# Third layer of a graph network: edge records of 64 numbers, one-hot rows compared in the second loop, scaling moved to VectorE

## The chip, the cores and the metric

The kernel runs on one core of a Trainium2 chip. Its engines are TensorE (PE, with its weight loads as PEld), VectorE (DVE), ScalarE (ACT), GpSimd (POOL) and SyncE (SP, which here only issues transfers). The metric is the device time of one execution in microseconds, as the median of several.

## The reference

Four message-passing layers over 6250 nodes and 206250 edges (sorted by target node), each followed by a residual and a layer norm. All layers keep 64 numbers per node. The change is in the third layer:

```python
def _mlp(h, W, b, gamma, beta):
    h = h @ W + b
    mu = jnp.mean(h, axis=0)
    var = jnp.var(h, axis=0)
    h = (h - mu) * jax.lax.rsqrt(var + EPS) * gamma + beta
    return h * jax.nn.sigmoid(h)
row, col = (edge_index[0], edge_index[1])
msg = _mlp(jnp.concatenate([x[row], edge_attr], axis=1), W1, b1, g1, be1)
sums = jax.ops.segment_sum(msg, col, num_segments=N)
cnt = jax.ops.segment_sum(jnp.ones((msg.shape[0],), msg.dtype), col, num_segments=N)
agg = sums / jnp.maximum(cnt, 1.0)[:, None]
return _mlp(jnp.concatenate([x, agg], axis=1), W2, b2, g2, be2)
```

The mean and variance of the first `_mlp` run over all edges. So every edge's `h` must exist before any edge can be normalised.

## The kernel before

Edges are worked in 403 groups of 512 (`GE`), a group being four columns (`SUB`) of 128 edges. Since edges are sorted by target, the targets of one group lie in a window of 24 nodes (`W`). A sum over targets is then a matmul of the messages of 128 edges (the stationary operand, 128x64) with a one-hot matrix of 128x24, whose entry is 1 where the edge's target, counted from the window's start (`rel`), equals the column number (`iota_w`).

The third layer has two loops over the edges:

- **The first loop** (prefix `e1_`, lines 1406 to 1621). For each group GpSimd gathers four times 128 rows of the node table (L180), TensorE multiplies the edge attributes (L1521), VectorE adds the two into `h` (L1580), and ScalarE and VectorE keep sums and sums of squares (L1550, L1584, L1587). VectorE also writes the group's one-hot rows behind the 256 values of `h` (L1575). SyncE stores the record of 4 x (64 + 24) numbers for each of 128 partitions to the DRAM tensor `h_edges` (L1489).
- **The second loop** (prefix `e2_`, lines 1623 to 1770) works on pairs of groups, 202 of them, the last holding one group. SyncE reads a pair's records (L1657) into one of 8 slots (`SLOTS_H`) as soon as the pair 8 before has been summed. GpSimd multiplies the values by `bn_scale`, one instruction a group (L1676). VectorE adds `bn_shift` to the pair in one instruction of 512 numbers a partition (L1701). ScalarE takes Silu of it into `msg` (L1745). TensorE does 16 matmuls (L1767), 8 a group, and VectorE adds each group's 64x24 result to `acc` at the window's start (L1715), which it first loads into registers (L1709).

The order within the second loop is set by semaphores and by VectorE's program: in step p it loads the two window starts, waits until pair p is summed, adds group 0, shifts pair p+2, and adds group 1. `hs` has 4 buffers, `msg` 2, and the PSUM result 2. GpSimd may scale pair p once the message of pair p-4 is made; ScalarE may make message p once pair p-2 is summed; TensorE may start pair p once the adds of pair p-2 are done. The loops of all engines are unrolled by 8 pairs (`TURN`); ScalarE's holds one load of its function table each turn.

Of the kernel before, what the change touches and what calls it, by code (L numbers as in the profile page):

```python
def build(nc, P, out, E):
# [19 lines left out]
    W = 24  # L21
# [8 lines left out]
    REC = D + W  # L30
# [48 lines left out]
    with whole:  # L79
# [5 lines left out]
        iota_w = sb("iota_w", [128, SUB, W])  # L85
# [98 lines left out]
        with ExitStack() as c:  # L184
# [55 lines left out]
            def _(pool):  # L240
# [5 lines left out]
                pool.iota(iota_w[:, :, :], pattern=[[0, SUB], [1, W]], base=0, channel_multiplier=0,  # L246
# [173 lines left out]
        with ExitStack() as c:  # L420
# [130 lines left out]
            def _(dve):  # L551
# [10 lines left out]
                def windows():  # L562
# [6 lines left out]
                    def combine(i, k):  # L569
                        i, k, g = slot(i, k)  # L570
                        nc.vector.tensor_tensor(comb[:, k, :, D:COMB], iota_w[:, :, :],
# [831 lines left out]
        with ExitStack() as c:  # L1403
# [158 lines left out]
            def _(dve):  # L1562
# [7 lines left out]
                def step(i, k, turning):  # L1570
                    g = i * RING + k
                    turn, m = quarter(i, k)
                    if not isinstance(turn, int) or turn > 0:
                        dve.wait_ge(s_out[m], turn * 16)
                    nc.vector.tensor_tensor(h[:, m, SUB * D:].rearrange("p (s w) -> p s w", s=SUB), iota_w[:, :, :],  # L1575
                                            bc_last(rel[:, bass.ds(g, 1), :].rearrange("p a s -> p (a s)"), W), ALU.is_equal)
# [46 lines left out]
        with ExitStack() as c:  # L1623
            PAIRS, TURN, SLOTS_H = (NG + 1) // 2, 8, 8
# [4 lines left out]
            hs = sb("e2_hs", [128, 4, 2 * SUB, D], ctx=c)  # L1629
            msg = sb("e2_msg", [128, 2, 2 * SUB, D], ctx=c)  # L1630
# [13 lines left out]

            @block.sync
            def _(sp):
# [3 lines left out]
                def windows():  # L1650
                    def step(i, k):
# [5 lines left out]
                        sp.dma_start(h[:, k, 0:n, :], h_edges[bass.ds(p * 2, n)].rearrange("q p r -> p q r")).then_inc(s_h[k], 16)  # L1657
# [3 lines left out]

            @block.gpsimd
            def _(pool):
                def general():
                    pool.sem_inc(scaled, 1)

                def windows():
                    pool.sem_inc(scaled, CR)

                    def step(i, k):  # L1670
                        p = i * TURN + k
                        n = groups_of(p)
                        pool.wait_ge(s_h[k], (i + 1) * 16)
                        pool.wait_ge(message, done(p - 4))
                        for q in range(n):
                            last = nc.gpsimd.tensor_tensor(hs[:, k % 4, q * SUB:(q + 1) * SUB], values(k, q), scale_bc, ALU.mult)  # L1676
                        last.then_inc(scaled, 1)
                    rounds(pool, step, PAIRS, TURN)

                by_flag(pool, general, windows)  # L1680

            @block.vector
            def _(dve):
                def general():
# [5 lines left out]
                    gen.vector(dve, make)  # L1690

                def windows():
                    dve.sem_inc(shifted, CR)
                    dve.sem_inc(added, 1)

                    def shift(i, k):
# [376 lines left out]
```

## Time and profile before

| | |
|---|---|
| median of 3 runs | 5583.12 us (5573.51 to 5590.11) |
| the profiled execution | 5587.96 us, its span 5586.1 us |
| first loop of the third layer | about 2752 to 4811 us of the span |
| second loop of the third layer | about 4811 to 5268 us |
| busy over the whole span | PE 71%, PEld 56%, DVE 48%, ACT 36%, POOL 62% |
| mean granted TensorE clock | 0.738 of full speed |

The profile shows one execution. A row of a group gives busy time, mean length of one instruction in ns, and the idle time of the engine just before it with what ended it. A row of the timeline gives start, duration, engine, line and operation; neighbouring instructions of one kind are merged. Instructions that an engine's sequencer handles by itself (register operations, branches) stand under names that end in q and do not count as busy.

### The profile page before, as it was taken

To read this page: it belongs to the slowest core of one execution; us is meant where nothing else is said; L and a number is where in the kernel's file an instruction comes from. 1 tells how busy PE (TensorE), PEld (TensorE's weight loads), DVE (VectorE), ACT (ScalarE), POOL (GpSimd) and SP (SyncE) were. 2 spreads that over 40 slices of the span, in tenths; PEclk is the share of its full clock that TensorE was granted. 3 is DMA by queue.
4 is the path that set the end of the run, shared out by engine and by line. 5 is a ranking of instruction groups with operands and counts; after the bars stand their busy time and mean duration, and the time that the engine had idled before them with its cause. 6 is when DMAs were issued, how large, how long until landed. Compare 5 with 4: busy or idle time off the path is not lost. (4 is left out here: it accounts for less than half of the span.)

```text
span 5586.1 us, 114369 instructions
## 1 busy us (share of the span) xinstructions
PE 3938.7 (71%) x27939; PEld 3125.8 (56%) x28140; DVE 2704.2 (48%) x10121; ACT 2030.7 (36%) x4324; POOL 3482.5 (62%) x3638
## 2 busy tenths in 40 slices
PE   5887888888887887989755555555555555488778
PEld 3555555555555553988644444444444444488678
DVE  6666766676666664333333333333333333355543
ACT  4666666666666663112111111111111111133421
POOL 6777777777777770000277777777777777688500
PEclk9999999999999995999855555555555555555589
DMA  3333333333333331878656565656566565455377
GB/s 90 99 102 99 102 99 100 101 100 101 99 101 100 99 97 56 335 282 321 219 168 168 168 168 159 176 158 175 161 170 166 167 170 157 129 167 166 103 289 287
DMA packets 744101, 863.01 MB, mean 154 GB/s; under 512 B 470730, under 2 KB 575643, under 8 KB 718651
## 3 DMA queue, kind: packets, MB, share of 16 engines
q1 hardware_dynamic: 626558, 751.31, 41.9%
q0 software_dynamic: 103168, 105.85, 9.5%
q10 hardware_dynamic: 14078, 3.21, 0.3%
q14 instruction: 272, 2.23, 0.1%
q8 instruction: 25, 0.41, 0.0%
HBM read 583.56 MB, written 276.43 MB: 154 GB/s over the span
## 5 line engine op out<-in xcount | busy, mean ns | idle before, releaser
L180 POOL DMA_INDIRECT e_rows<-tab_t,e_idx x1612 | 1551.4, 962 | 1093.4 <-DMA e_idx<-in_src_l 610.4
L180 POOL DMA_INDIRECT l_comb<-in_x_rows,l_idx x1612 | 1578.8, 979 | 518.6 <-issue 486.4
L1521 PE MATMUL e_p<-w_e1e,e_att 64*128 64x64 f32 x3224 | 785.2, 422 | 657.4 <-DVE e_h L1580 552.2
L1521 PEld LDWEIGHTS e_p<-w_e1e,e_att 64*128 64x128 f32 x3224 | 716.6, 325 | 726.5 <-issue 726.5
L1580 DVE TENSOR_TENSOR e_h<-e_p,e_rows 128x256 f32<-128x256 f32 x403 | 170.6, 423 | 1402.3 <-DMA e_rows<-tab_t,e_idx 1398.5
L1550 ACT ACTIVATE e_sq<-e_h 128x256 f32<-128x256 f32 x403 | 168.0, 417 | 1735.8 <-DVE e_h L1580 1735.8
L581 DVE TENSOR_SCALAR l_hot_key<-l_iota_k,keys 128x392 bf16<-128x392 f16 x1612 | 543.3, 337 | 0.0
L1529 PE MATMUL e_b<-ident_b,e_blk 128*128 128x128 bf16 x2401 | 294.9, 312 | 327.7 <-ACT e_turned_b L1539 327.7
L696 PE MATMUL l_ps_c<-l_hot_key,l_hot_lane 128*128 128x512 bf16 x1411 | 454.1, 393 | 79.2 <-DVE l_hot_key L581 64.5
L727 PEld LDWEIGHTS l_ps_m<-w_m,l_hid 81*128 81x128 f32 x3224 | 445.2, 203 | 77.4 <-ACT l_hid L814 28.9
L711 PE MATMUL l_ps_t<-ident,l_comb 128*88 128x128 f32 x1612 | 262.7, 287 | 286.5 <-DMA l_comb<-in_x_rows,l_idx 284.3
L727 PE MATMUL l_ps_m<-w_m,l_hid 81*128 81x128 f32 x3224 | 462.3, 290 | 0.0
L798 ACT CAST l_chunk_counts<-l_ps_c 128x784 bf16<-128x784 f32 x403 | 327.3, 812 | 370.9 <-PE l_ps_c L696 363.9
L1529 PEld LDWEIGHTS e_b<-ident_b,e_blk 128*128 128x128 bf16 x2401 | 249.6, 161 | 356.7 <-issue 350.9
L1092 PE MATMUL gs_ps<-y,gs_blocks 128*128 128x192 bf16 x4802 | 419.9, 248 | 41.6 <-DMA gs_blocks<-counts 41.3
L720 PE MATMUL l_ps_h<-l_comb_t,l_w_all 128*80 128x512 f32 x806 | 448.2, 639 | 0.0
L580 DVE TENSOR_SCALAR l_hot_lane<-l_iota_k,keys 128x128 bf16<-128x128 f16 x1612 | 432.8, 269 | 17.9 <-issue 12.8
L1092 PEld LDWEIGHTS gs_ps<-y,gs_blocks 128*128 128x128 bf16 x4802 | 407.7, 142 | 45.1 <-issue 42.0
L1767 PE MATMUL e_s<-e_h,e_msg 128*64 128x24 f32 x3224 | 368.6, 281 | 90.6 <-ACT e_msg L1745 69.6
L609 DVE TENSOR_TENSOR l_win_counts<-l_win_counts,l_chunk_counts 128x392 bf16 x1209 | 430.3, 356 | 1.7 <-DVE l_win_counts L598 0.2
L1676 POOL TENSOR_TENSOR e_hs<-e_h,bn_scale 128x256 f32<-128x256 f32 x403 | 349.9, 894 | 108.4 <-ACT e_msg L1745 81.1
L1767 PEld LDWEIGHTS e_s<-e_h,e_msg 128*64 128x64 f32 x3224 | 355.1, 225 | 104.7 <-issue 104.5
(252 smaller groups left out, 5271.8 us busy)
## 6 DMA issues: line engine op xcount, KB each, us to landing
gs_blocks<-counts SPq DMA_DIRECT2D x98, 1568.0 KB, 8.3
counts<-l_win_counts SPq DMA_DIRECT2D x403, 294.0 KB
e_blk<-counts SPq DMA_DIRECT2D x49, 1568.0 KB
turned_counts<-e_turned_b SPq DMA_DIRECT2D x49, 1568.0 KB
r_blocks<-turned_counts SPq DMA_DIRECT2D x49, 1568.0 KB, 8.4
h_edges<-e_h SPq DMA_DIRECT2D x403, 176.0 KB
e_h<-h_edges SPq DMA_DIRECT2D x201, 352.0 KB
e_att<-in_att_t SPq DMA_DIRECT2D x403, 128.0 KB, 2.7
```

The lines of the kernel that those rows point to most:

```text
L180: nc.gpsimd.indirect_dma_start(out=to[:, k, s, 0:D], out_offset=None, in_=tab, in_offset=bass.IndirectOffsetOnAxis(ap=idx[:, at:at + 1], a ...
L580: nc.vector.tensor_scalar(hot_lane[:, k % 2, s, :], iota_k[:, 0:LANES], lane, None, ALU.is_equal)
L581: last = nc.vector.tensor_scalar(hot_key[:, k % 2, s, 0:KEYS], iota_k[:, :], key, None, ALU.is_equal)
L609: nc.vector.tensor_tensor(to, to, chunk_counts[:, m, s - 1, :], ALU.add).then_inc(piled, 1)
L696: last = nc.tensor.matmul(ps_c[:, s, :], hot_lane[:, k % 2, half * 2 + s, :], hot_key[:, k % 2, half * 2 + s, :], start=True, stop=True)
L720: nc.tensor.matmul(ps_h[k % 2][0:H, :], w_all[:, k, :], comb_t[:, k, :], start=True, stop=True).then_inc(hidden, 1)
L727: last = nc.tensor.matmul(ps_m[:, s * 2 * D:(s + 1) * 2 * D], hid[0:H + 1, k % 2, s * 128:(s + 1) * 128], w_m2[:, :], start=True, stop=True)
L1092: last = nc.tensor.matmul(run.ps[k % 2][:, 0:parts], run.stationary(k, h), run.y3[:, h, 0:parts], start=h == 0, stop=not itself and h == H ...
L1521: last = nc.tensor.matmul(ps_p[k % 2][:, s * D:(s + 1) * D], att[:, k, s * LANES:(s + 1) * LANES], w_e1e[:, :], start=True, stop=True)
L1529: last = nc.tensor.transpose(ps_b[j % 2][:, n * LANES:(n + 1) * LANES], blk[:, :, j * BATCH + n], ident_b[:, :])
L1676: last = nc.gpsimd.tensor_tensor(hs[:, k % 4, q * SUB:(q + 1) * SUB], values(k, q), scale_bc, ALU.mult)
L1767: last = nc.tensor.matmul(ps_s[k % 2][0:D, q * W:(q + 1) * W], msg[:, k % 2, q * SUB + s, :], h[:, k, q, at:at + W], start=s == 0, stop=s ...
```

## The change

A record keeps only the 64 values of each edge (`REC = D`), so the first loop no longer compares and stores less. The second loop compares for the one-hot rows itself, a pair at a time (192 numbers a partition), into a ring of 8 buffers, `places`; `iota_w` is doubled for it. GpSimd's part of the second loop goes: VectorE does its two multiplications. Scaling, comparison and shift run four pairs ahead of the sums instead of two (`AHEAD`), with 8 buffers of `hs` and 4 of `msg`, and the loops are unrolled by 16 pairs instead of 8. The slots of `h` stay at 8.

```diff
-    REC = D + W
+    REC = D
...
-        iota_w = sb("iota_w", [128, SUB, W])
+        iota_w = sb("iota_w", [128, 2 * SUB, W])
...
-                    nc.vector.tensor_tensor(h[:, m, SUB * D:].rearrange("p (s w) -> p s w", s=SUB), iota_w[:, :, :],
-                                            bc_last(rel[:, bass.ds(g, 1), :].rearrange("p a s -> p (a s)"), W), ALU.is_equal)
...
-            PAIRS, TURN, SLOTS_H = (NG + 1) // 2, 8, 8
+            PAIRS, TURN, SLOTS_H, AHEAD = (NG + 1) // 2, 16, 8, 4
...
-            hs = sb("e2_hs", [128, 4, 2 * SUB, D], ctx=c)
-            msg = sb("e2_msg", [128, 2, 2 * SUB, D], ctx=c)
+            hs = sb("e2_hs", [128, 8, 2 * SUB, D], ctx=c)
+            msg = sb("e2_msg", [128, 4, 2 * SUB, D], ctx=c)
+            places = sb("e2_places", [128, 8, 2 * SUB, W], ctx=c)
...
+            def landed(i, k):
+
+                return (i * (TURN // SLOTS_H) + k // SLOTS_H + 1) * 16
...
-            @block.gpsimd
-            def _(pool):
...
-                        pool.wait_ge(s_h[k], (i + 1) * 16)
-                        pool.wait_ge(message, done(p - 4))
-                        for q in range(n):
-                            last = nc.gpsimd.tensor_tensor(hs[:, k % 4, q * SUB:(q + 1) * SUB], values(k, q), scale_bc, ALU.mult)
-                        last.then_inc(scaled, 1)
...
+                    def scale(i, k):
+                        i, k = i + k // TURN, k % TURN
+                        n = groups_of(i * TURN + k)
+                        dve.wait_ge(s_h[k % SLOTS_H], landed(i, k))
+                        for q in range(n):
+                            last = nc.vector.tensor_tensor(hs[:, k % 8, q * SUB:(q + 1) * SUB], values(k % SLOTS_H, q), scale_bc, ALU.mult)
+                        last.then_inc(scaled, 1)
 
                     def shift(i, k):
                         i, k = i + k // TURN, k % TURN
                         p = i * TURN + k
                         n = groups_of(p)
+                        nc.vector.tensor_tensor(places[:, k % 8, 0:n * SUB], iota_w[:, 0:n * SUB, :],
+                                                bc_last(rel[:, bass.ds(p * 2, n), :].rearrange("p g s -> p (g s)"), W), ALU.is_equal)
                         dve.wait_ge(scaled, done(p))
-                        nc.vector.tensor_tensor(hs[:, k % 4, 0:n * SUB], hs[:, k % 4, 0:n * SUB], shift_bc[:, 0:n * SUB], ALU.add).then_inc(shifted, 1)
-                    for k in range(2):
+                        nc.vector.tensor_tensor(hs[:, k % 8, 0:n * SUB], hs[:, k % 8, 0:n * SUB], shift_bc[:, 0:n * SUB], ALU.add).then_inc(shifted, 1)
+                    for k in range(AHEAD):
+                        scale(0, k)
                         shift(0, k)
...
                             if q == 0 and ahead:
-                                shift(i, k + 2)
+                                scale(i, k + AHEAD)
+                        if ahead:
+                            shift(i, k + AHEAD)
...
-                        act.wait_ge(summed, done(p - 2))
-                        nc.scalar.activation(msg[:, k % 2, 0:n], hs[:, k % 4, 0:n], ACT.Silu).then_inc(message, 1)
+                        act.wait_ge(summed, done(p - 4))
+                        nc.scalar.activation(msg[:, k % 4, 0:n], hs[:, k % 8, 0:n], ACT.Silu).then_inc(message, 1)
...
-                                at = SUB * D + s * W
-                                last = nc.tensor.matmul(ps_s[k % 2][0:D, q * W:(q + 1) * W], msg[:, k % 2, q * SUB + s, :], h[:, k, q, at:at + W],
+                                last = nc.tensor.matmul(ps_s[k % 2][0:D, q * W:(q + 1) * W], msg[:, k % 4, q * SUB + s, :], places[:, k % 8, q * SUB + s, :],
```

## Rows read from the trace of the kernel before

**Rows 1.** Windows: the second loop, and one turn of the first layer's big loop.

```profile
core 0: us, PE busy (x) PEld busy (x) DVE busy (x) ACT busy (x) POOL busy (x), PEclk, DMA share, GB/s
4811.00:5268.00 457.00, 368.60 (x3224) 355.12 (x3224) 226.33 (x605) 156.43 (x227) 349.91 (x403) 0.50 0.55 159
1530.30:1570.88 40.58, 33.25 (x221) 21.18 (x225) 28.16 (x120) 26.73 (x56) 30.82 (x33) 0.96 0.37 101
```

**Rows 2.** Groups by line in the second loop, shapes kept apart (4811 to 5268).

```profile
L1767 PE MATMUL e_s<-e_h,e_msg 128*64 128x24 f32 x3224 | 368.6, 281 | 90.6 <-ACT e_msg L1745 69.6 <-DVE acc L1715 11.1
...
L1676 POOL TENSOR_TENSOR e_hs<-e_h,bn_scale 128x256 f32<-128x256 f32 x403 | 349.9, 894 | 108.4 <-ACT e_msg L1745 81.1 <-issue 27.3
L1701 DVE TENSOR_TENSOR e_hs<-e_hs,bn_shift 128x512 f32<-128x512 f32 x201 | 186.0, 925 | 19.1 <-POOL e_hs L1676 19.1
L1745 ACT ACTIVATE e_msg<-e_hs 128x512 f32<-128x512 f32 x201 | 123.9, 628 | 241.8 <-DVE e_hs L1701 241.6
...
L1745 ACT ACT_TABLE_LOAD x25 | 32.1, 1283 | 56.3 <-DVE e_hs L1701 56.3
```

**Rows 3.** Waits in the second loop, longest in total first.

```profile
ACT e_msg L1745 <- DVE e_hs L1701: 242.5, 153, 3.2
DVE acc L1715 <- PE e_s L1767: 209.6, 201, 2.5
```

**Rows 4.** Timeline of the second loop: start, duration, engine, line.

```profile
5002.27 0.99 DVE L1701 TENSOR_TENSOR e_hs<-e_hs,bn_shift 128x512 f32<-128x512 f32 x1
...
5003.36 1.28 ACT L1745 ACT_TABLE_LOAD   x1 [1.45 <-DVE e_hs L1701]
...
5005.43 3.58 PE L1767 MATMUL e_s<-e_h,e_msg 128*64 128x24 f32 x32 [1.50 <-ACT e_msg L1745]
...
5007.52 0.17 DVE L1715 TENSOR_TENSOR acc<-acc,e_s 64x24 f32 x1 [2.38 <-PE e_s L1767]
```

**Rows 5.** Groups by line in the first loop (2755 to 4810).

```profile
L180 POOL DMA_INDIRECT e_rows<-tab_t,e_idx x1612 | 1551.4, 962 | 1093.4 <-DMA e_idx<-in_src_l 610.4 <-issue 483.0
...
L1575 DVE TENSOR_TENSOR e_h<-iota_w,rel 128x96 f32<-128x96 f32 x403 | 97.6, 242 | 0.0
```

**Rows 6.** Timeline of the last pairs of the second loop, POOL already done.

```profile
5257.99 8.02 PE L1767 MATMUL e_s<-e_h,e_msg 128*64 128x24 f32 x72 [0.21 <-ACT e_msg L1745]
...
5261.80 0.68 DVE L1701 TENSOR_TENSOR e_hs<-e_hs,bn_shift 128x512 f32<-128x512 f32 x1
5262.40 0.17 DVE L1715 TENSOR_TENSOR acc<-acc,e_s 64x24 f32 x1
...
5266.15 0.17 DVE L1715 TENSOR_TENSOR acc<-acc,e_s 64x24 f32 x1 [0.38 <-PE e_s L1767]
```

**Rows 7.** Timeline of VectorE in the first loop.

```profile
3505.66 0.42 DVE L1587 TENSOR_TENSOR e_sum_h<-e_sum_h,e_h 128x256 f32<-128x256 f32 x1
3506.00 0.25 DVE L1575 TENSOR_TENSOR e_h<-iota_w,rel 128x96 f32<-128x96 f32 x1
```

**Rows 8.** One line's instructions, VectorE's queue: L1709 (register load).

```profile
L1709 DVEq TENSOR_LOAD <-base x202: 315/528/543, 4831.4 to 5265.6; - x101
```

**Rows 9.** Page, part 6: issues, KB each, median us from issue to landing.

```profile
e_att<-in_att_t SPq DMA_DIRECT2D x403, 128.0 KB, 2.7
```

**Rows 10.** Timeline of the start of the second loop.

```profile
4814.32 20.88 SPq L1657 DMA_DIRECT2D e_h<-h_edges  x9
4827.94 7.76 POOL L1676 TENSOR_TENSOR e_hs<-e_h,bn_scale 128x256 f32<-128x256 f32 x10 [26.97 <-issue]
...
4832.75 2.51 PE L1767 MATMUL e_s<-e_h,e_msg 128*64 128x24 f32 x22 [25.97 <-ACT e_msg L1745]
4834.85 0.17 DVE L1715 TENSOR_TENSOR acc<-acc,e_s 64x24 f32 x1 [2.46 <-PE e_s L1767]
```

**Rows 11.** One line's instructions, GpSimd's queue: L1674, the wait for the transfer.

```profile
L1674 POOLq FUSED_REGOPS  x25: 43/43/53, 4819.4 to 5236.5; - x25
```

**Rows 12.** DMA queues in one turn of the first layer's big loop: packets, MB, share.

```profile
q14 instruction: 5, 0.04, 0.3%
```

More of the change, by code:

```diff
@@ L245, in _ @@
                                    base=0, pattern=[[-1, 128]], channel_multiplier=1).then_inc(consts, 1)
-                pool.iota(iota_w[:, :, :], pattern=[[0, SUB], [1, W]], base=0, channel_multiplier=0,
+                pool.iota(iota_w[:, :, :], pattern=[[0, 2 * SUB], [1, W]], base=0, channel_multiplier=0,
                           allow_small_or_imprecise_dtypes=True).then_inc(consts, 1)
@@ L570, in combine @@
                         i, k, g = slot(i, k)
-                        nc.vector.tensor_tensor(comb[:, k, :, D:COMB], iota_w[:, :, :],
+                        nc.vector.tensor_tensor(comb[:, k, :, D:COMB], iota_w[:, 0:SUB, :],
                                                 bc_last(rel[:, bass.ds(g, 1), :].rearrange("p a s -> p (a s)"), W), ALU.is_equal).then_inc(combined, 1)
@@ L1656, in step @@
                         n = groups_of(p)
-                        sp.dma_start(h[:, k, 0:n, :], h_edges[bass.ds(p * 2, n)].rearrange("q p r -> p q r")).then_inc(s_h[k], 16)
+                        sp.dma_start(h[:, k % SLOTS_H, 0:n, :], h_edges[bass.ds(p * 2, n)].rearrange("q p r -> p q r")).then_inc(s_h[k % SLOTS_H], 16)
                     peeled(sp, step, PAIRS, TURN)
                 by_flag(sp, general, windows)
-            @block.gpsimd
-            def _(pool):
[L1664 to L1672, printed above, removed]
-                        pool.wait_ge(s_h[k], (i + 1) * 16)
-                        pool.wait_ge(message, done(p - 4))
-                        for q in range(n):
-                            last = nc.gpsimd.tensor_tensor(hs[:, k % 4, q * SUB:(q + 1) * SUB], values(k, q), scale_bc, ALU.mult)
-                        last.then_inc(scaled, 1)
-                    rounds(pool, step, PAIRS, TURN)
-                by_flag(pool, general, windows)
             @block.vector
@@ L1692, in windows @@
                 def windows():
-                    dve.sem_inc(shifted, CR)
+                    for s_ in (scaled, shifted):
+                        dve.sem_inc(s_, CR)
                     dve.sem_inc(added, 1)
+                    def scale(i, k):
[5 more added lines that the diff above has]
+                        last.then_inc(scaled, 1)
                     def shift(i, k):
@@ L1707, in step @@
                         n = groups_of(p)
-                        ahead = not isinstance(i, int) or p + 2 < PAIRS
+                        ahead = not isinstance(i, int) or p + AHEAD < PAIRS
                         _, starts = nc.values_load_multi_w_load_instructions(
@@ L1717, in step @@
                             if q == 0 and ahead:
-                                shift(i, k + 2)
-                    turns = (PAIRS - 3) // TURN
+                                scale(i, k + AHEAD)
+                        if ahead:
+                            shift(i, k + AHEAD)
+                    turns = (PAIRS - 1 - AHEAD) // TURN
                     with dve.Fori(0, turns) as i:
```

## The prediction

> **What bounds the kernel now.** I read the stretches that the change touches first (the windows), then the groups of instructions by line in each, then the waits, then the timeline of a few pairs.
>
> The first loop is GpSimd's. Its 1612 gathers take 0.962 us each, and 483.0 us over 1612, or 0.30 us, lie between two of them with nothing to wait for [rows 5]. 1612 x 1.262 = 2034 us of the 2056 us from 2755 to 4811. VectorE only follows.
>
> The second loop is nobody's alone: in its 457 us TensorE is busy 369, GpSimd 350, VectorE 226 and ScalarE 156 [rows 1]. The first and the last pair's first add start at 4834.85 and 5266.15 (the last row is that of the 202nd pair), so a pair takes 431.3 / 201 = 2.146 us [rows 6, 10]. TensorE by itself needs less: 72 matmuls unbroken in 8.02 us, or 1.78 us for a pair's 16 [rows 6], and the two pairs after a stall take 3.58 us, 1.79 each [rows 4]. What is missing is told by the waits: ScalarE waits 242.5 us for the shift, VectorE's add waits 209.6 us for the sums [rows 3]. That is a ring: sums of p, shift of p+2, Silu of p+2, sums of p+2. Two things feed it. The shift takes 0.925 us in the mean [rows 2], but 0.68 us when GpSimd has finished [rows 6]: the two engines slow each other. And each turn of 8 pairs holds a table load of 1.283 us on ScalarE, 25 in all [rows 2]; behind one, TensorE stands 1.50 us and the next add 2.38 us [rows 4].
>
> **The change, part by part.**
>
> *First loop.* VectorE loses 403 comparisons of 0.242 us [rows 5]. They cost nothing now, since the engine has time left and the gathers set the pace; I take 0. Each group's store shrinks by 48 KB, 27%. Were all of the 22 us that GpSimd's sum leaves (2056 - 2034) owed to busy transfers, they could come back; a loss has no source, as nothing is added there. 0, with 22 us as the far bound of a gain.
>
> *What VectorE has to do per pair in the second loop.* An operation of 256 numbers lasts 0.42 us and the next starts 0.34 us after it; the comparison of 96 behind it lasts 0.25 [rows 7]. A shift of 512 lasts 0.68, the next operation starts 0.60 us after it [rows 6]. So one followed by another costs its length less 0.08. Per pair:
> - two multiplications of 256: 2 x 0.34 = 0.68. The shape is in the trace for other lines, and the broadcast operand is that of the shift;
> - the comparison, 192 numbers: between 0.25 (96) and 0.42 (256), by the slope of 1.06 ns a number 0.35, less 0.08 = 0.27;
> - the shift without GpSimd beside it: 0.60;
> - two adds of 24 at 0.17 - 0.08: 0.18, taken as 0.20.
>
> Sum 1.75 us. It is the floor on this engine, and just under TensorE's 1.78.
>
> *The sequencer of VectorE.* The register load of the window starts takes 0.528 us, a register operation beside it 0.075 [rows 8]. Today they lie in the engine's wait. In the new step the queue stands before the shift until the second multiplication has signalled: 0.10 + 0.34 + 0.42 = 0.86 us after the first add. Then come the shift's dispatch, the register operation, the load, and the wait and address of the next add: 0.60 us from rows, and perhaps 0.3 to 0.4 for the small operations and the gaps between them that I have no row for (an estimate). That gives 1.8 to 1.9 us, while the engine still has add, comparison and shift to do. So the load is nearly covered, not quite. If the queue could dispatch the shift only when the engine reached it, at 0.10 + 0.68 + 0.10 + 0.27 = 1.15 us, the same tail gives 2.1 to 2.2. I take 1.85, by the nearer arithmetic, plus 0.3 us a turn for the branch (an estimate), 0.02 a pair: 1.87 us, ends 1.78 (TensorE) and 2.2.
>
> *The ring.* TensorE may start p+2 once the second add of p is done, about 1.0 us into step p; its sums are wanted at the start of step p+2, 3.7 us into step p. They need 1.8 us and a handover, or twice 1.8 if the pair before is still running, so TensorE keeps up with little to spare. Shift and Silu now stand four pairs ahead and leave the ring. The table load, 1.283 + 0.628 us [rows 2] every 16 pairs, is shorter than the three pairs of messages in stock: 0, where it is some 1.5 us a turn now [rows 4]. Without that stock it would cost 12 x 1.5 = 18 us.
>
> *Transfers.* SyncE asks for the records of p+8 when p is summed, VectorE wants them in step p+4, 4 x 1.87 = 7.5 us later. 128 KB land in 2.7 us [rows 9], the pair's records are 256 KB now where they were 352, and DMA is 55% busy [rows 1]. Hidden; late they would be only if landing took more than 7.5 us, and VectorE's scale with the second add, the shift and the next sum behind it would then stand.
>
> *The start.* SyncE issues at 4814.32, GpSimd's queue has passed its wait for the first records at 4819.4 [rows 10, 11], but the first multiplication starts at 4827.94, idle before it with no releaser shown but issue [rows 10]. TensorE starts at 4832.75. VectorE has no such start in the trace: scale, comparison and shift from 4819.4 in 1.6 us, then table load and Silu 1.9, so TensorE starts near 4823. 10 us gained; if the 8.5 us belong to the transfers after all, 1 to 2.
>
> *The sum.* VectorE begins at 4819.4, does four pairs ahead of its first step in 4 x 1.55 = 6.2 us, then 198 steps at 1.87 = 370.3, then the last four pairs at TensorE's pace, some 6 us: last add at 5201.9 instead of 5266.15. That is 64 us less: 54 from the pace, 10 from the start. What follows the loop waits for its last add and is unchanged. The profiled execution took 5587.96 us, so 5524; it lies 4.8 us over the median of the runs, and against that I forecast 5519 us.
>
> **Rivals.**
>
> *TensorE loses its instructions each turn.* Its loop body grows from 256 weight loads and matmuls to 512. The first layer's loop has 221 + 225 = 446 a turn [rows 1], and its turn goes with five instruction packets [rows 12], so a body of that size is fetched anew. What stalls that brings I see nowhere in the rows at hand. Priced by a transfer's 2.7 us [rows 9], up to 12 turns x 2.7 = 32 us, or the same from small losses in handing the sums between two engines whose paces are so close: pace 2.0, gain 38, 5545. By the Trainium skill (Runtime: NRT & Kernel Launch, Instruction fetch mechanics), a taken branch to a target outside the engine's small instruction window must fetch it before execution goes on. That speaks for this rival; no row here shows a matmul waiting for it.
>
> *The load is not covered.* The 2.2 us above: 201 x 0.054 = 11 us lost, 10 gained at the start: 5584, no change. For it: each step has one load of 0.528 us and a wait in the queue ahead of it. Against it: in today's timeline the add after a shift of 0.68 starts 0.60 us after it, though the queue works on the next load meanwhile.
>
> *VectorE end to end (slower).* If waits between its operations make each cost its full length, and the tail of the queue 0.18 more, a pair costs 2 x 0.17 + 2 x 0.42 + 0.35 + 0.68 + 0.18 = 2.39 us: 201 x 0.244 = 49 lost, 10 gained, 5622. It decides from 2.28 us a pair. For it: most of these operations signal or follow a semaphore. Against it: [rows 7], where the same overlap holds across semaphores.
>
> *TensorE at 2.4 GHz.* Its clock is at half, 1.2 GHz, all through the loop [rows 1], also about the 8 us unbroken. If the denser matmuls raise it, TensorE's 1.78 becomes about 0.9 and VectorE's floor of 1.75 is met at best: 5519 - 198 x 0.12 = 5495. [...]
>
> **How the numbers follow.** Forecast (pace 1.78 to 1.95) 0.62; pace near 2.0 to 2.1 with stalls 0.20; clock raised 0.05; load uncovered 0.07; end to end 0.06. 0.3% of the time, 17 us, is about what a measurement tells from no change. Faster: 0.62 + 0.20 + 0.05 = 0.87; same 0.07; slower 0.06. The range leaves out the last two cases and the worst of the second: low 5495 (the floor of VectorE or TensorE), high 5556 (pace 2.05: 64 - 36 = 28 us gained, 5555).
>
> **What would show it.** The first adds 1.85 to 1.9 us apart instead of 2.146; shift 0.69 us; multiplications 0.42; comparison 0.35; first matmul of the loop 8 us after the first issue, not 18; 13 or so table loads, and TensorE not idle behind them; VectorE's busy time near 202 x 2.22 = 448 us, overlaps counted twice, in a loop of about 390; the first loop still 2056 us. Wrong it would be if VectorE idles after the shift while its queue loads, if TensorE idles once a turn for nothing shown, or if the first records land later than 4819.4.

## The result, and the profile after

The changed kernel takes 5488.89 us (median of 4 runs, 5480.7 to 5495.61) against 5581.4 us for the kernel before beside it: ratio 0.9833, 95% interval 0.9813 to 0.9853, so 92.5 us less. The forecast was 64 us less, 5519 us, with 5495 as the low end: the direction and the main place (the second loop) were right, the size was not, and the result lies 6 us below the range.

Between the two profiled executions (spans 5586.1 and 5487.5 us) the 98.6 us divide so, from the timelines:

| stretch | before | after | less | forecast |
|---|---|---|---|---|
| start to the first gather of the first loop | 2754.5 | 2752.4 | 2.1 | 0 |
| first to last gather of the first loop | 2045.5 | 2031.5 | 14.0 | 0 |
| last gather to SyncE's first issue of the second loop | 14.3 | 14.5 | -0.2 | 0 |
| first issue to first add of the second loop | 20.5 | 10.0 | 10.5 | 10 |
| first to last first-of-pair add (201 intervals) | 431.3 | 359.1 | 72.2 | 54 |
| last add to the end | 319.9 | 320.0 | -0.1 | 0 |

The runs below show which of these differences come again: 72.2 us of the loop, 10.5 of its start and 5.2 of the 14.0 in the first loop, together 88 of the 92.5 us. The other 4 to 5 us are within what executions of one kernel differ by (15 us among the four of the changed kernel).

A pair takes 359.1 / 201 = 1.787 us in the mean, where the forecast had 1.87. The windows of the second loop after, without its start and end (columns as in [rows 1]):

```profile
core 0: us, PE busy (x) PEld busy (x) DVE busy (x) ACT busy (x) POOL busy (x), PEclk, DMA share, GB/s
4830.00:5150.00 320.00, 315.21 (x2852) 311.54 (x2851) 313.39 (x1070) 125.25 (x190) 0.00 (x0) 0.50 0.51 146
```

TensorE and VectorE are both busy 98% of the 320 us, GpSimd not at all, and the granted clock stays at half, 1.2 GHz. The groups by line, to be held against [rows 2]:

```profile
L1763 PE MATMUL e_s<-e_places,e_msg 128*64 128x24 f32 x3224 | 356.4, 281 | 20.3 <-ACT e_msg L1742 15.1 <-DVE acc L1710 5.2
...
L1685 DVE TENSOR_TENSOR e_hs<-e_h,bn_scale 128x256 f32<-128x256 f32 x403 | 150.7, 412 | 7.4 <-DMA e_h<-h_edges 7.2 <-issue 0.2
L1695 DVE TENSOR_TENSOR e_hs<-e_hs,bn_shift 128x512 f32<-128x512 f32 x201 | 135.7, 675 | 0.0
...
L1692 DVE TENSOR_TENSOR e_places<-iota_w,rel 128x192 f32<-128x192 f32 x201 | 68.8, 342 | 0.0
L1710 DVE TENSOR_TENSOR acc<-acc,e_s 64x24 f32 x403 | 66.7, 166 | 10.6 <-issue 5.3 <-PE e_s L1763 3.1
L1742 ACT ACT_TABLE_LOAD x12 | 15.4, 1283 | 24.1 <-DVE e_hs L1695 24.1
```

The shift takes 0.675 us in the mean where it took 0.925, and GpSimd no longer runs beside it; a multiplication takes 0.412, a comparison 0.342, an add 0.166. The forecast used 0.68, 0.42, 0.35 and 0.17. Of ScalarE's table loads 12 are left, and TensorE's idle time in the loop is 20.3 us, 15.1 of them its first wait; it was 90.6, its first wait (26.0 us) among them.

One step of VectorE, from the add that opens a pair to the next such add:

```profile
5000.85 0.16 DVE L1710 TENSOR_TENSOR acc<-acc,e_s 64x24 f32 x1
5000.94 0.74 DVE L1685 TENSOR_TENSOR e_hs<-e_h,bn_scale 128x256 f32<-128x256 f32 x2
...
5001.61 0.16 DVE L1710 TENSOR_TENSOR acc<-acc,e_s 64x24 f32 x1
5001.70 0.34 DVE L1692 TENSOR_TENSOR e_places<-iota_w,rel 128x192 f32<-128x192 f32 x1
5001.97 0.67 DVE L1695 TENSOR_TENSOR e_hs<-e_hs,bn_shift 128x512 f32<-128x512 f32 x1
5002.57 0.16 DVE L1710 TENSOR_TENSOR acc<-acc,e_s 64x24 f32 x1
```

No operation waits: 5000.85 to 5002.57 is 1.72 us a pair. The register load that step makes, by its line's instructions in that stretch:

```profile
L1704 DVEq TENSOR_LOAD <-base x1: 529/529/529, 5001.8 to 5001.8; - x1
```

It runs in VectorE's queue from 5001.8 for 0.529 us. The shift itself starts at 5001.97 only. So the queue dispatches the shift and goes on to the load ahead of the shift's start, and the next add comes 0.24 us after the load's end. Two small operations of the queue fill these 0.24 us, and the add starts 0.06 us after the second of them ends, so the queue and the shift let it in at nearly the same moment.

The start of the second loop, against [rows 10]:

```profile
4798.39 31.57 SPq L1660 DMA_DIRECT2D e_h<-h_edges  x21
4801.91 0.76 DVE L1685 TENSOR_TENSOR e_hs<-e_h,bn_scale 128x256 f32<-128x256 f32 x2 [7.21 <-DMA e_h<-h_edges]
...
4803.65 1.28 ACT L1742 ACT_TABLE_LOAD   x1 [10.83 <-DVE e_hs L1695]
...
4805.72 3.58 PE L1763 MATMUL e_s<-e_places,e_msg 128*64 128x24 f32 x32 [15.08 <-ACT e_msg L1742]
...
4808.38 0.17 DVE L1710 TENSOR_TENSOR acc<-acc,e_s 64x24 f32 x1 [0.22 <-issue]
```

VectorE multiplies 3.5 us after SyncE's first issue, where GpSimd began 13.6 us after it; TensorE starts 7.3 us after it instead of 18.4.

### The profile page after: what moved, and what is told of

It reads as the page before. It is cut to its first block and busy times, and to the rows that moved or that the text cites. A ratio compares the mean times of both kernels' runs of the same rounds, so it can differ in the third digit from the quotient of the medians.

```text
span 5487.5 us, 113469 instructions
## 1 busy us (share of the span) xinstructions
PE 3917.1 (71%) x27939; PEld 3116.3 (57%) x28140; DVE 2765.0 (50%) x10323; ACT 2016.5 (37%) x4311; POOL 3108.9 (57%) x3235
## 5 line engine op out<-in xcount | busy, mean ns | idle before, releaser
L1763 PE MATMUL e_s<-e_places,e_msg 128*64 128x24 f32 x3224 | 356.4, 281 | 20.3 <-ACT e_msg L1742 15.1
L1763 PEld LDWEIGHTS e_s<-e_places,e_msg 128*64 128x64 f32 x3224 | 352.2, 224 | 25.1 <-issue 22.3
L711 PEld LDWEIGHTS l_ps_t<-ident,l_comb 128*88 128x88 f32 x1612 | 158.4, 125 | 363.3 <-DMA l_comb<-in_x_rows,l_idx 346.7
```

Of the source, the lines that this page charges most:

```text
L711: last = nc.tensor.transpose(ps_t[k % 2][0:COMB, s * 128:(s + 1) * 128], comb[:, k, s, :], ident[:, :])
L1763: last = nc.tensor.matmul(ps_s[k % 2][0:D, q * W:(q + 1) * W], msg[:, k % 4, q * SUB + s, :], places[:, k % 8, q * SUB + s, :], start=s == ...
```

## The experiments

Paces are those between the first and the last pair's first add, as above; "between turns" is the usual interval inside a turn. Times with an interval are medians of 4 timed runs or more, on one chip with the kernel before; times without one are of a single run, which is used for its trace above all. Chips differ (the kernel before had medians of 5573.1 us beside the run without the comparison, 5591.9 beside the one with the filler, and 5571.9 beside the kernel after run again), so paces and stretches are compared across chips, and times on one chip only. In the code cuts ... stands for lines left out.

### What sets the pace: queue, operations or TensorE

**The load twice, second not used.**

```diff
+                        nc.values_load_multi_w_load_instructions(base[0:1, bass.ds(p * 2, n)], ...)
                         dve.wait_ge(summed, done(p))
```

> The kernel after, with a second, unused load of the window starts in each step of VectorE's queue. The changed kernel paces at 1.787 us a pair over the 201 intervals between first and last first add (the first add at 4808.38, the last at 5167.50), where the forecast had 1.87, because it took the queue (wait for the scale, then shift, load, next add) to need 1.85. Theory A (the queue needs close to 1.75 and only its small operations were over-counted): a second load of 0.53 us and about 0.1 of register work shows nearly whole, pace 2.2 to 2.4, second loop some 100 us longer. Theory B (the queue runs far ahead and no load of this length reaches the path): pace stays within 0.03 of 1.787.

The trace holds 202 loads, as many as the kernel after: what nobody used was not built. The run tells nothing of the queue; it is the kernel after once more, pace 1.786 us, 5493.5 us.

**The load twice, both used.**

```diff
+                        _, again = nc.values_load_multi_w_load_instructions(base[0:1, bass.ds(p * 2, n)], ...)
+                        starts = [*starts[:1], *again[1:]]
                         dve.wait_ge(summed, done(p))
```

> The kernel after, with the window starts loaded twice a step, one value used of each load. (The second load of the earlier run was not used and left no instruction in the trace: 202 loads there as in the kernel after, so that run was the kernel after once more.) Between turns the kernel after paces at 1.72 us; its trace has the load start 0.16 us before the shift does and the next add 0.24 us after the load's end, just when the shift lets it in. Theory A (the queue's path equals the operations' sum): 0.53 us and its register work show nearly whole, 2.25 to 2.4 us. Theory B (slack in the queue): under 1.9.

Pace 2.340 us, 2.30 between turns, 5601.8 us in one run. VectorE's timeline:

```profile
5002.91 0.67 DVE L1695 TENSOR_TENSOR e_hs<-e_hs,bn_shift 128x512 f32<-128x512 f32 x1
5004.21 0.17 DVE L1714 TENSOR_TENSOR acc<-acc,e_s 64x24 f32 x1 [0.63 <-issue]
```

The shift starts at 5002.91 and the next add 1.30 us later instead of 0.60; VectorE stands idle for 0.63 us of it, waiting for its own queue ("issue"). The step is 2.30 - 1.72 = 0.58 us longer, which is the second load (0.53 us) and most of its register work. So the queue has next to no slack: its path is as long as the operations' sum. Theory A holds.

**Without the comparison.**

```diff
-                        nc.vector.tensor_tensor(places[:, k % 8, 0:n * SUB], ...)
...
+                for k in range(8):
+                    nc.vector.tensor_tensor(places[:, k, 0:2 * SUB], ...)
```

> Leaves out the comparison of each pair in the second loop (eight pairs' one-hot rows are made once ahead of it and used for all), so the sums are those of wrong columns. It takes 0.27 us of VectorE's 1.75 away. If VectorE's operations alone set the pace, it falls to what TensorE can do, 1.71 to 1.78. If the queue's path sets it (the comparison lies beside it, not on it), it stays at 1.787. If it falls well below 1.70, TensorE's own need was taken too high.

The buffers are filled once, ahead of the loop, so the rows are those of the first pairs throughout. Pace 1.794 us, 1.75 between turns; 5486.7 us in one run. Though 0.27 us of VectorE's operations are gone, nothing is gained. VectorE's waits from 4830 to 5100:

```profile
DVE acc L1711 <- issue: 34.3, 150, 0.7
```

150 adds now wait 34.3 us for their own queue ("issue"), 0.23 each in the mean and 0.18 in an ordinary step, and none waits for TensorE's sums. The comparison is free, since it lies beside the queue's path. That path is 0.91 us in this kernel from the second multiplication's end to the next add, against 0.89 in the kernel after, which is why the step is even 0.03 us longer.

**Half the matmuls.**

```diff
-                            for s in range(SUB):
+                            for s in range(SUB // 2):
...
```

> Leaves out half of the matmuls of the second loop (two of four columns of each group), so half of the edges are not summed. TensorE's need falls from 1.75 to about 0.9 us a pair. If VectorE's operations set the pace it stays at 1.75 to 1.79; if TensorE does, it falls to VectorE's next limit, below 1.72. With the run without the comparison this tells whether the two engines tie.

Pace 1.779 us, 1.72 between turns, as in the kernel after; 5485.9 us in one run. The waits from 4830 to 5100:

```profile
PE e_s L1763 <- DVE acc L1710: 116.9, 150, 1.3
DVE acc L1710 <- PE e_s L1763: 4.3, 10, 0.5
```

TensorE waits 116.9 us for adds and VectorE next to nothing for sums. TensorE does not set the pace of the kernel after.

**One multiplication of 512 numbers a pair.** It shortens the queue's path and the operations' sum together.

```diff
-                        for q in range(n):
-                            last = nc.vector.tensor_tensor(hs[:, k % 8, q * SUB:(q + 1) * SUB], values(k % SLOTS_H, q), scale_bc, ALU.mult)
...
+                        both = h[:, k % SLOTS_H, 0:n, :].rearrange("p q (s f) -> p (q s) f", f=D)
+                        nc.vector.tensor_tensor(hs[:, k % 8, 0:n * SUB], both, bn_scale[:, :].unsqueeze(1).to_broadcast([128, n * SUB, D]), ALU.mult).then_inc(scaled, 1)
```

> The kernel after with one multiplication of 512 numbers a pair instead of two of 256. It takes 0.08 us of VectorE's 1.72 and the same of the queue's path; TensorE alone paces at 1.71 (the last four pairs of the loop). If all three tie, as the runs without the comparison (1.75 between turns) and with half the matmuls (1.72) say, the pace stays within 0.02 of 1.787 and the time within 5 us of the kernel after. If TensorE has slack it falls to 1.71 in the mean, 15 us less.

> The kernel with one multiplication a pair once more, beside the kernel after. Its pace was 1.73 against 1.787, so 11 us less than the kernel after, if nothing else moves. The expectation ahead of its first run, no gain, would be borne out by a difference under 5 us.

Pace 1.730 us both times, 11.4 us less over 201 pairs. A window of its second loop (columns as in [rows 1]):

```profile
4830.00:5150.00 320.00, 318.45 (x2950) 317.27 (x2949) 313.80 (x922) 128.84 (x195) 0.00 (x0) 0.50 0.51 151
```

TensorE is busy 318.45 of 320 us: now it is the bound, at 1.71 us a pair. The first run gave 5486.45 us, ratio to before 0.9804 (0.9786 to 0.9823); the second 5476.9 us, 0.9817 (0.9798 to 0.9836), beside the kernel after at 5491.6 us, 0.9844 (0.9824 to 0.9863). The medians differ by 14.7 us, the traces' loops by 11.4; the intervals of the two ratios overlap, so the traces carry this claim. The expectation of no gain is not borne out, nor the full 15 us. Between turns TensorE's 1.71 us is only 0.01 below the 1.72 of the kernel after. What is gained besides is the turn's delay: behind a turn VectorE now runs at 1.66 us a pair until it has caught up with TensorE, so a turn of 16 pairs takes 27.80 us instead of 28.72.

**A filler for TensorE's clock,** on top of the last.

```diff
+                        nc.tensor.matmul(ps_f[:, 0:2 * COLS], ident_b[:, :], y3[0][:, 0:2, 0:COLS], start=True, stop=True)
...
```

> As the run with one multiplication, with a bf16 matmul of 384 columns more per pair whose result nobody reads. TensorE's clock stands at 1.2 GHz all through the second loop though it is 98% busy. If the filler brings the clock to 2.4 GHz, the pair's 16 matmuls take about 0.9 us and the filler 0.2, and the pace is VectorE's 1.64 and the turn's 1.0 us: 1.70, some 15 to 18 us less than the kernel after. If the clock stays, TensorE needs 1.71 + 0.33 = 2.04: 50 us more.

Pace 2.262 us; 5590.99 us, ratio 1.0002 (0.9992 to 1.0012). Its window of the same 320 us:

```profile
4830.00:5150.00 320.00, 320.00 (x2401) 266.20 (x2401) 245.97 (x707) 100.39 (x151) 0.00 (x0) 0.50 0.39 116
```

TensorE is busy without a gap and its clock stays at 0.50, that is 1.2 GHz. The filler costs 2.26 - 1.71 = 0.55 us a pair, not the 0.33 that I had put down.

### Depth or move

**The kernel after, scale back on GpSimd.**

```diff
+            @block.gpsimd
+            ...
-                            if q == 0 and ahead:
-                                scale(i, k + AHEAD)
```

GpSimd's part is that of the kernel before, on 8 buffers and so up to 8 pairs ahead.

> The kernel after with one part undone: the two multiplications of a pair are GpSimd's again, up to eight pairs ahead; the comparison, the shift and all depths stay. VectorE then has 1.07 us of work a pair if alone, GpSimd 2 x 0.69 alone and 2 x 0.89 as in the kernel before. If the two engines slow each other as before, GpSimd needs 1.8 to 2.3 us a pair and sets a pace of 1.9 to 2.2, and the start is 8.5 us later: 30 to 90 us slower than the kernel after. If the gain came from depth and turn length alone, the pace is TensorE's, 1.75 to 1.80, and only the start's 8 to 9 us are lost.

5517.3 us, ratio 0.9895 (0.9872 to 0.9918), pace 1.924 us, first issue to first add 16.3 us instead of 10.0: by the traces 28 us more in the loop and 6 at its start. Groups of its second loop:

```profile
L1680 POOL TENSOR_TENSOR e_hs<-e_h,bn_scale 128x256 f32<-128x256 f32 x403 | 389.5, 1004 | 21.5 <-issue 21.5
...
L1707 DVE TENSOR_TENSOR e_hs<-e_hs,bn_shift 128x512 f32<-128x512 f32 x201 | 243.1, 1210 | 8.3 <-POOL e_hs L1680 8.3
...
L1704 DVE TENSOR_TENSOR e_places<-iota_w,rel 128x192 f32<-128x192 f32 x201 | 87.1, 433 | 4.6 <-issue 4.4
```

GpSimd needs 2 x 1.004 us a pair, the shift 1.210 instead of 0.675, the comparison 0.433 instead of 0.342. The two engines slow each other more than in the kernel before. Only a part of that can be the comparison's, which has come to stand beside GpSimd: the next run, with the same depths and no comparison in this loop, has 0.947 and 1.109 us, where the kernel before had 0.894 and 0.925.

**The kernel before, with only the depths and turns of the kernel after.**

```diff
-            PAIRS, TURN, SLOTS_H = (NG + 1) // 2, 8, 8
-            hs = sb("e2_hs", [128, 4, 2 * SUB, D], ctx=c)
-            msg = sb("e2_msg", [128, 2, 2 * SUB, D], ctx=c)
+            PAIRS, TURN, SLOTS_H, AHEAD = (NG + 1) // 2, 16, 8, 4
+            hs = sb("e2_hs", [128, 8, 2 * SUB, D], ctx=c)
+            msg = sb("e2_msg", [128, 4, 2 * SUB, D], ctx=c)
...
-                                shift(i, k + 2)
+                                shift(i, k + AHEAD)
...
```

> The kernel before with the depths and turns of the kernel after, and nothing else: four pairs ahead, 8 buffers of hs, 4 of msg, turns of 16; the records keep their 88 numbers, GpSimd still scales. The kernel after with the scale back on GpSimd paced at 1.92. Theory A (depth is most of the gain, contention of the two engines the rest): pace 1.82 to 1.95, the loop's part of the gain 40 to 65 of its 72 us, start as before. Theory B (moving the scale is what pays): pace 2.05 to 2.15.

5506.2 us, ratio 0.9877 (0.9861 to 0.9894), pace 1.816 us. So 201 x (2.146 - 1.816) = 66 us of the loop's 72 come from depth and longer turns alone, without moving anything; this run does not part the two. Groups from 4830 to 5170:

```profile
L1772 PE MATMUL e_s<-e_h,e_msg 128*64 128x24 f32 x2992 | 340.2, 281 | 0.2
L1681 POOL TENSOR_TENSOR e_hs<-e_h,bn_scale 128x256 f32<-128x256 f32 x374 | 340.3, 947 | 0.0
...
L1706 DVE TENSOR_TENSOR e_hs<-e_hs,bn_shift 128x512 f32<-128x512 f32 x187 | 207.3, 1109 | 0.1
```

A step of VectorE:

```profile
5001.02 0.17 DVE L1720 TENSOR_TENSOR acc<-acc,e_s 64x24 f32 x1 [0.51 <-PE e_s L1772]
5001.13 1.11 DVE L1706 TENSOR_TENSOR e_hs<-e_hs,bn_shift 128x512 f32<-128x512 f32 x1
5002.16 0.16 DVE L1720 TENSOR_TENSOR acc<-acc,e_s 64x24 f32 x1
```

GpSimd has no idle time left: 2 x 0.947 us, less the overlap of neighbouring operations, is the pace. But a ring is at its limit as well. The messages are ready 3.3 us before TensorE starts on them, and yet VectorE's first add waits 0.51 us a pair for its sums, because TensorE starts each pair 0.24 us after VectorE's second add of two pairs before, and that add stands behind a shift that takes 1.11 us beside GpSimd. Which of the two would hold the pace alone, this run does not show; both come from GpSimd and VectorE working side by side.

The move to VectorE adds 201 x (1.816 - 1.787) = 6 us and, at the start, from 17.2 us to 10.0, another 7; the other 3 us of the start's gain (20.5 to 17.2) came with the depths, without the move. On one chip, the kernel after is 14.6 us below this one (5491.6).

**The kernel after, depth undone.**

```diff
-            PAIRS, TURN, SLOTS_H, AHEAD = (NG + 1) // 2, 16, 8, 4
+            PAIRS, TURN, SLOTS_H, AHEAD = (NG + 1) // 2, 16, 8, 2
...
-                        act.wait_ge(summed, done(p - 4))
+                        act.wait_ge(summed, done(p - 2))
```

> The kernel after with depth undone: two pairs ahead, two message buffers; VectorE still does all, turns of 16. If the depth matters only for the table load, it costs 1.5 us in 12 turns, 18 us, pace 1.88. If the ring binds as in the kernel before (sums 1.95, add and scale 0.9, comparison and shift 0.95, Silu 0.75: 4.5 us for two pairs), pace 2.2 to 2.3 and some 90 us more, so that the move to VectorE alone would have been worth nothing.

Pace 2.422 us, 5632.7 us in one run, above the kernel before (5591.9 on that chip). Waits from 4830 to 5100:

```profile
ACT e_msg L1742 <- DVE e_hs L1695: 175.8, 98, 3.6
...
DVE acc L1710 <- PE e_s L1763: 67.5, 55, 2.4
PE e_s L1763 <- ACT e_msg L1742: 62.8, 52, 2.4
```

The ring of [rows 3] is back, and longer by the work that VectorE now does within it: the pace is above the 2.2 to 2.3 us expected. Intervals alternate between 1.86 and 2.84 us, with one of 4.22 a turn. The move without the depth, even with the longer turns, makes the kernel slower; depth is what makes it harmless.

**Turns of 8.**

```diff
-            PAIRS, TURN, SLOTS_H, AHEAD = (NG + 1) // 2, 16, 8, 4
+            PAIRS, TURN, SLOTS_H, AHEAD = (NG + 1) // 2, 8, 8, 4
```

> The kernel after with turns of 8 pairs instead of 16. In the kernel after a turn costs 1.0 us beside 16 x 1.72: 0.5 at VectorE's branch, the rest just before and after it. If the turn's cost is the branch's, 12 or 13 turns more add 12 us, pace 1.85. If the table loads, twice as many, reach the path in spite of four messages in stock, another 1 to 1.5 us each, 12 to 18 us more.

Pace 1.840 us, 5504.4 us in one run: 201 x 0.053 = 10.7 us more for 12 turns more of VectorE's loop (24 instead of 12), 0.9 us each. In the trace a turn of 8 takes 14.81 us, 1.05 over 8 x 1.72; the interval with the branch has 0.5 of that, the first intervals behind it the rest. Twice the table loads bring nothing beyond the turn's own cost, so four messages in stock hide them.

### The first loop

**Comparison put back; stores of 88 numbers put back; both.**

```diff
+                    nc.vector.tensor_tensor(unused[:, m], iota_w[:, 0:SUB, :], bc_last(rel[:, bass.ds(g, 1), :].rearrange("p a s -> p (a s)"), W), ALU.is_equal)
                     dve.wait_ge(product, done(g))
```

```diff
-    h_edges = dram("h_edges", (NG, LANES, SUB * REC))
+    h_edges = dram("h_edges", (NG, LANES, SUB * COMB))
...
-            h = sb("e1_h", [128, 4, SUB * REC], ctx=c)
+            h = sb("e1_h", [128, 4, SUB * COMB], ctx=c)
...
```

> The kernel after, with the comparison put back into the first loop (written to a tile of its own that nobody reads); the stores stay 128 KB a group. From the first gather to the last, the first loop takes 2045.5 us in the kernel before and 2031.5 in the kernel after (2031 to 2034 in four other kernels with the new first loop); the forecast had no change. Theory A (VectorE's comparison, 403 of them, slows GpSimd's gathers): 2043 to 2047. Theory B (the 48 KB a group of stores did, by way of the transfers): stays at 2030 to 2034. The second loop is as in the kernel after.

> The kernel after, with the first loop storing records of 88 numbers again, the last 24 of each left at zero; no comparison there. The second loop reads the 64 values only. Theory B (bytes stored): first loop 2043 to 2047 us. Theory A (comparison): 2030 to 2034.

> The kernel after with both put back in the first loop, comparison into the record and the wide store. Both theories: 2045 us, as in the kernel before. If it stays near 2032, neither the comparison nor the bytes made the 14 us, and the place of the tiles or chance did.

**The two kernels once more.**

> The kernel after once more, on the chip of the three others. Loop pace 1.787, first loop from its second gather to its last 2030 us.

> The kernel before once more. Its profile had the first gather of the first loop last 6.44 us (beside VectorE's clearing of acc, 5.30 us, that had begun 0.03 us earlier) and 2038.8 us from the second gather to the last; kernels with the new first loop had 1.19 us and 2026 to 2032. If both belong to the kernel, they come again; if the 9 us between 2038.8 and 2030 are that execution's alone, it shows 2030 to 2034 now.

Single runs took 5485.2 us (comparison back), 5498.9 (wide store back), 5488.6 (both back) and 5592.4 (before again); the kernel after again took 5491.6 (ratio 0.9844, 0.9824 to 0.9863). The question is answered by the traces, split at the second gather:

| kernel | comparison in the first loop | first gather lasts | second to last gather |
|---|---|---|---|
| before; before again | yes | 6.44; 6.43 us | 2038.8; 2033.6 us |
| before, deeper | yes | 6.50 | 2032.4 |
| comparison back; both back | yes | 6.43; 6.40 | 2031.9; 2032.8 |
| after; after again | no | 1.19; 1.19 | 2030.0; 2032.0 |
| wide store back | no | 1.19 | 2031.2 |
| ten others with the first loop of after | no | 1.19 each | 2026.1 to 2032.4 |

Neither theory as stated holds. The bytes do nothing that shows (2031.2). The comparison goes with 5.2 us in one gather. Over the other 1611 the kernels with it are 1 to 3 us longer in the mean, and that is not clear of the scatter: 2031.9 to 2033.6 with it, the first execution apart, and 2026.1 to 2032.4 without it. Of the 9 us between 2038.8 and 2030.0, 5.2 belong to that one profiled execution, since the same kernel gave 2033.6 the second time, and the other 3.6 are no more than the kernels without the comparison differ among themselves. The first gather in the kernel before, again:

```profile
2756.21 5.30 DVE L1568 MEMSET acc<- 64x6296 f32 x1 [1.77 <-issue]
2756.24 6.43 POOL L180 DMA_INDIRECT e_rows<-tab_t,e_idx  x1 [602.38 <-DMA e_idx<-in_src_l]
2761.44 0.18 DVE L1575 TENSOR_TENSOR e_h<-iota_w,rel 128x96 f32<-128x96 f32 x1
```

and in the kernel after:

```profile
2752.40 1.19 POOL L180 DMA_INDIRECT e_rows<-tab_t,e_idx  x1 [596.51 <-DMA e_idx<-in_src_l]
2752.44 5.30 DVE L1568 MEMSET acc<- 64x6296 f32 x1 [1.77 <-issue]
2753.89 0.94 POOL L180 DMA_INDIRECT e_rows<-tab_t,e_idx  x1 [0.30 <-issue]
```

In both the clearing of `acc` runs beside it, and in the kernel after the first gathers pass during it at full speed. What differs is what stands behind the clearing in VectorE's queue: the comparison, an operation with two inputs in SBUF.

**The kernel before, the clearing held back.**

```diff
+                dve.wait_ge(s_rows[0], 64)
                 nc.vector.memset(acc[0:D, :], 0.0)
```

> The kernel before with VectorE's clearing of acc (5.30 us) held back until the first group's gathers have landed. In five kernels with the comparison in the first loop the first gather lasted 6.4 us, in eleven without it 1.19, and each time the clearing had begun just before it or just after it. If the clearing holds the gather, the first gather takes 1.2 us here in spite of the comparison, and the first loop from first to last gather is about 5 us shorter than in the kernel before again (2040.4). If the comparison does it by itself, 6.4 us again.

```profile
2762.57 1.19 POOL L180 DMA_INDIRECT e_rows<-tab_t,e_idx  x1 [604.42 <-DMA e_idx<-in_src_l]
...
2776.54 7.09 POOL L180 DMA_INDIRECT e_rows<-tab_t,e_idx  x1 [0.30 <-issue]
2777.40 5.30 DVE L1569 MEMSET acc<- 64x6296 f32 x1 [16.58 <-issue]
2782.63 0.19 DVE L1576 TENSOR_TENSOR e_h<-iota_w,rel 128x96 f32<-128x96 f32 x1
```

The first gather takes 1.19 us, so the comparison does not hold it by itself. But the gather that begins 0.86 us ahead of the late clearing lasts 7.09 us, until after the comparison that follows the clearing. The 5 us have only moved: first to last gather is 2044.9 us, against 2045.5 and 2040.4 in the two runs of the kernel before (5601.5 us in one run). In the thirteen traces with nothing of the kind behind the clearing no gather was held. So a gather was held where the clearing ran and the comparison was queued behind it, and nowhere else. That a waiting two-input operation already claims what the gather needs is a reading that fits; the traces show the pattern, not the mechanism.

## Why the prediction was off, step by step

**The queue of VectorE: the step that failed.** The prediction let VectorE's queue, and not its operations, set the pace, and put the queue's path at 1.85 us, above the 1.75 us of the operations. Two things went wrong with this term. It was added up too high: 0.86 us to the second multiplication's end, 0.60 from rows and "perhaps 0.3 to 0.4" are 1.76 to 1.86, where the text has "1.8 to 1.9" and takes 1.85. And it was estimated high: the trace has 0.83 us up to the second multiplication's end (5000.85 to 5001.68) and 0.89 from there to the next add (5002.57), 1.72 together between turns. The structure was right: the run with two loads shows the queue on the path, and the run without the comparison shows it setting the pace when the operations are fewer. Path and operations tie at 1.72 us; the floor, put at 1.75, was a little high too. The term was 0.13 us a pair too high, over 201 pairs 26 us.

**The turn.** Put at 0.3 us in 16 pairs, it costs 1.787 - 1.720 = 0.067 us a pair, 1.07 us in 16. A part of that is VectorE's branch (one add a turn waits 0.43 us for the queue), the rest small delays in the next few pairs, whose cause no run parts further. This took 0.047 x 201 = 9 us back. Together the two make the 17 us by which the loop's gain was too small.

**TensorE's own need.** It was put at 1.78 and 1.79 us from stretches that end with a matmul's full length (0.28 us). The matmuls start 0.107 us apart, so 16 need 1.71, which the run with one multiplication reaches. The forecast's lower ends used 1.78 and 1.75.

**The first loop.** Taken as 0, with 22 us as the far bound of a gain. It gave 14.0 us between the profiled executions: 5.2 in its first gather, and 8.8 over the rest, of which 5.2 did not come again and the other 3.6 are not clear of the scatter. The argument "VectorE only follows" looked at time, not at what an operation of VectorE does to a gather beside it.

**What held.** The floor by operations (durations within 0.01 us). The ring, and that depth removes it (the run with depth undone shows it back). The table load hidden by the stock of messages (turns of 8). The contention of GpSimd and VectorE, gone. The start's size, 10.5 us where 10 was forecast; but the forecast gave it all to the move, and 3.3 of it came with the depths alone, where GpSimd's first multiplication starts 9.2 us after the first issue instead of 13.6. Why it does is open. The transfers, hidden: VectorE waits for one of them once, 7.2 us at the start.

**The split between the parts,** which the prediction did not give, is the runs' main addition: of the loop's 72 us, 66 are the depth's and the longer turns'.

**The rivals.** TensorE losing its instructions each turn: no. Its loop body has 512 weight loads and matmuls, and the queues of the kernel after from 4840 to 5150 show none of the packets of [rows 12] and three on another queue of instruction packets:

```profile
q8 instruction: 3, 0.05, 0.1%
```

All three come before 4893. From there to 5160, nine turns, no queue has an instruction packet.

So a body of 512 was not fetched anew each turn, and the inference from the first layer's loop was wrong; whose packets those are, its rows do not say. The Trainium skill (Runtime: NRT & Kernel Launch, Instruction fetch mechanics) has a taken branch fetch its target first where that lies outside the window of instructions at hand; no such fetch shows in these nine turns. The load uncovered: no, though it came near; it is covered to within what the trace resolves. VectorE end to end: no, neighbours overlap by 0.08 us throughout. TensorE at 2.4 GHz: no. The Trainium skill (TensorE: Matmul & The Clock Gate, Part 1: The HAM clock gate) has sustained activity release the clock. Here 98% busy, and 100% with the filler, over 320 us did not, and the measurement decides.

**The range.** Its low end, 5495, took the floor of 1.75 us for the loop and nothing for the first loop, though the prediction itself had named up to 22 us there. The pace that came, 1.787, lies inside the forecast's own 1.78 to 1.95. With 5 us for the first loop and a floor of 1.72 the low end would have been 5484, below the result.

## What to carry to other kernels

Where two engines hand work round a ring, first try depth before moving work: four pairs ahead and half as many turns gave 66 of 72 us here, the move of work 6 (and 7 at the start), and the move without depth lost time. Price an engine by two sums, its operations start to start and its queue's own path (from the last semaphore waited for, through register loads, to the next dispatch): here they were equal, and only an edit that shortened both helped. An operation on an engine with time to spare is not always free: here one comparison went with a gather held for 5.2 us.

## What the runs showed of the hardware

- VectorE's queue works on a register load (0.53 us, from 5001.80) while the engine is in one operation and has the next still to do (5001.70 and 5001.97). A second load in each step cost 0.58 us a pair.
- A gather of GpSimd (0.95 us in the mean, the first 1.19) passes beside VectorE's clearing of 5.30 us unharmed in the thirteen traces without the comparison, and one lasts 6.4 to 7.1 us in the six where the two-input comparison stands behind the clearing.
- Side by side with GpSimd's multiplication a VectorE add of 512 numbers takes 0.93 to 1.21 us in the mean instead of 0.68, and GpSimd's own 0.89 to 1.00 instead of 0.71 to 0.73.
- GpSimd's first multiplication after the gathers began 13.6 to 15.3 us after SyncE's first issue in three traces with the old depths, 8.5 us and more after its queue had passed the wait for the data, and 8.0 and 9.2 us after the issue in the two with eight buffers; in the kernel after, VectorE's began 3.5 us after it. In the kernels that kept it on GpSimd, first issue to first add took 16.3 to 22.2 us, in the others 10.0 to 11.5.
- TensorE's clock stayed at 1.2 GHz through 320 us of fp32 matmuls at 98% to 99.5% busy, and a bf16 matmul of 384 columns a pair did not raise it.
